# Attention with top-64 scores: transposes ahead of the second count, marks on ScalarE, a looped search, and a reordered flag

## The chip, the cores and the metric

The kernel runs on one core of a Trainium2 chip. The metric is the device time of one execution in microseconds (us). A core has five engines with their own instruction streams: TensorE (PE; its weight loads are PEld in the profile), VectorE (DVE), ScalarE (ACT), GpSimd (POOL) and SyncE (SP), which issues the transfers. They meet only at semaphores.

## The reference

Eight sequences of 1024 rows and 256 features pass through one attention layer and one feed-forward-like layer, each with a layer norm in front and a residual behind:

```python
q = rope((x @ Wq.T) as 16 heads of 64);  k, v = 4 heads of 64, each shared by 4 query heads; k = rope(k)
scores = einsum('bhqd,bhkd->bhqk', q, k) / sqrt(64), causal
threshold = top_k(scores, 64)[..., -1:]          # the 64th largest of each row
scores = where(scores < threshold, -1e30, scores)
out = softmax(scores) @ v;  x = x + out @ Wo.T
# second layer: 16 heads of 16, softmax over queries, two l2 norms, gelu, residual
```

Everything in the change lies in the first layer. What is costly there is the 64th largest score of every row, for 16 heads of 1024 rows.

## The kernel before

All engines loop over the 8 sequences (b) and inside over the 16 heads (j). Rows are cut into 8 tiles of 128; tile i has (i + 1) * 128 columns, because of the causal mask. Tile 0 is treated apart (`first_tiles`). For tiles 1 to 7 the 64th largest is found by guesses and counts, not by a full search.

In iteration j, VectorE works for two heads, j and j - 1:

- `take_variances(j)`, `first_guess(j)`: a threshold guess from the mean and the spread of the scores; ScalarE gives the square root (L735).
- `take_window(j - 1, i)`, three groups of tiles among the rest: the largest 16 of the tile with all scores above the limit removed (L1100, L1102, L1104).
- `rotate`: the rotary embedding of newly projected queries or keys, two multiplies out of PSUM (L959 with the cosine, L961 with the sine). GpSimd adds the two (`add_ropes`).
- `second_guess(j)`, `choose(j - 1)`, `third_guess(j)`: each guess needs a count from ScalarE; `third_guess` begins with L1047 and ends with the `limit` (L1092). `choose` picks the threshold out of the window and sums, per tile, which rows it found (`good`).
- every fourth head `add_out`: the output projection of a group of four heads is added (L1190).
- `take_out(j - 2)`: the values of head j - 2 are scaled out of PSUM (L1175).
- `search_again(j - 1)`: a product on TensorE (`flags`, L490) has counted the rows found; VectorE copies it (`found`, L1139), loads it in a register and branches. For a tile with a row not found it searches fully: 8 maxima and 7 replacements (L1148, L1151, L1154), written out for each of the 7 tiles.
- `probabilities(j - 1, i)` (L1164), alternating with `take_scores(j + 1, i - 1)` (L977) and `take_moments` (L1010).

ScalarE's order is: square root, `count(j, 0)`, `take_some(j - 2, ...)` for tiles 0 to 5 (it copies transposed probabilities out of PSUM, L718), `count(j, 1)`, `take_some` for tiles 6 and 7, the projection's transposes (`take_o1`, L728) every fourth head, `exponentials1(j - 1)` (L706), `count(j, 2)`. A count is one Sign pass a tile with a running sum (L699).

GpSimd removes the scores above the limit for head j, tile by tile, in two operations (`take_off`): a comparison times a very negative number (L875), and an addition (L878).

TensorE's order is: `flags(j - 1)`, `scores(j + 1)` (L479), transposes of tiles 0 and 1 of head j - 1 (L499), the early projections of the next group (`project_early`, L439), then value products (`values`, L512) alternating with the transposes of tiles 2 to 7, and every fourth head `project_out` (L532, L543). Two PSUM slots carry the scores, projections and flags in turn, two more the transposes. Two lines hold the order that matters for ScalarE and for TensorE:

```python
for i in range(2, ST):
    turn_probs(j - 1, i)
    values(j - 1, i - 1)
```

## Time and profile before

| what | value |
|---|---|
| median of 3 runs | 10494.04 us (10490.47 to 10498.48) |
| profiled execution, its time | 10494.72 us |
| profiled execution, its span | 10492.6 us |
| VectorE busy | 7596.6 us, 72% of the span |
| TensorE busy | 6750.4 us, 64% |
| ScalarE busy | 5431.2 us, 52% |
| GpSimd busy | 4156.5 us, 40% |

The span is what lies between the first and last instruction of the profiled execution; its time holds a little more. Busy shares are means over a kernel with two very different layers. One sequence is an eighth of the span, and its attention part lies in front of its feed-forward part. The heads named in the rows below are those of the third sequence. A row of the waits names the waiting engine and line, the releaser, the total, how many there were and the longest.

### The profile page before, as it was taken

What the parts mean: (1) busy time and instruction counts of PE and PEld (TensorE: products, weight loads), DVE (VectorE), ACT (ScalarE), POOL (GpSimd) and SP (SyncE); (2) the same over time, 40 slices, a digit from 0 to 9 for tenths busy, and PEclk for the clock granted to TensorE, in tenths of its full rate; (3) what the DMA queues carried; (4) which work ended last, traced back from release to release, by engine and by line L of the source; (5) the groups of instructions that cost most, each with busy time, mean ns of one, the idle gap of its engine ahead of it and who ended that gap; (6) DMA issues with size and microseconds to landing.
All of it is one profiled execution on the core that took longest, in us unless ns stands there. A gap on an engine that the chain in (4) does not pass through costs nothing. (4 is left out here: it accounts for less than half of the span.)

```text
span 10492.6 us, 118413 instructions
## 1 busy us (share of the span) xinstructions
PE 6750.4 (64%) x30080; PEld 4263.2 (41%) x30080; DVE 7596.6 (72%) x17598; ACT 5431.2 (52%) x11120; POOL 4156.5 (40%) x2383
## 2 busy tenths in 40 slices
PE   5665757567566676566656666666675766656766
PEld 3444235452344523445235441444523545234552
DVE  7777667866777667776677766777766876677766
ACT  4554645446444564455645546444564555644546
POOL 4544055440544405444045530544404544054530
PEclk7777877768767787777877678776687777876768
DMA  0000100001000010000100001000010000100001
GB/s 23 5 5 2 65 17 5 5 2 65 16 5 5 4 63 16 5 5 5 63 16 5 5 14 64 5 5 5 2 65 17 5 5 4 63 16 5 5 11 60
DMA packets 99737, 199.13 MB, mean 19 GB/s; under 512 B 7568, under 2 KB 24336, under 8 KB 98832
## 3 DMA queue, kind: packets, MB, share of 16 engines
q1 hardware_dynamic: 98832, 189.50, 5.2%
q8 instruction: 270, 4.42, 0.2%
q14 instruction: 635, 5.20, 0.2%
HBM read 113.98 MB, written 75.50 MB: 18 GB/s over the span
## 5 line engine op out<-in xcount | busy, mean ns | idle before, releaser
L875 POOL TENSOR_SCALAR big<-big,limit 128x256 f32<-128x256 f32 (+6 forms) x896 | 2309.7, 2578 | 2209.1 <-DVE limit L1092 2209.1
L699 ACT ACTIVATE sign<-big,guess 128x256 bf16<-128x256 f32 (+6 forms) x2688 | 2185.5, 815 | 473.0 <-DVE guess L1039 237.6
L479 PE MATMUL banks<-kT,qT 128*128 128x512 f32 (+3 forms) x3072 | 1531.0, 631 | 955.6 <-DVE big L977 875.1
L512 PE MATMUL banks<-v,probT 128*128 128x64 f32 x9216 | 1642.9, 348 | 576.1 <-ACT probT L718 576.1
L512 PEld LDWEIGHTS banks<-v,probT 128*128 128x128 f32 x9216 | 1618.5, 268 | 645.9 <-ACT probT L718 401.9
L1284 DVE TENSOR_REDUCE nmax<-banks 128x1 f32<-128x1024 f32 x1024 | 1216.7, 1216 | 303.4 <-PE banks L609 296.8
L878 POOL TENSOR_TENSOR big<-big 128x256 f32<-128x256 f32 (+6 forms) x896 | 1403.0, 1566 | 74.7
L735 ACT ACTIVATE spread<-mean_var 128x7 f32<-128x7 f32 x128 | 26.6, 208 | 2593.5 <-DVEq L1026 2593.5
L1164 DVE SCALAR_TENSOR_TENSOR big<-big,thr 128x128 f32<-128x128 f32 (+7 forms) x1024 | 1057.2, 1048 | 348.1 <-issue 344.0
L479 PEld LDWEIGHTS banks<-kT,qT 128*128 128x128 f32 x3072 | 629.2, 238 | 1577.3 <-DVE big L977 1069.6
L789 ACT ACTIVATE big<-banks,nmax 128x1024 f32<-128x1024 f32 x1024 | 1127.8, 1112 | 239.5 <-PE banks L622 187.5
L499 PE MATMUL banks<-ident,big 128*128 128x128 f32 x4608 | 890.2, 340 | 487.6 <-ACT probT L718 402.8
L718 ACT ACTIVATE probT<-banks 128x512 f32<-128x512 f32 (+3 forms) x1536 | 690.3, 483 | 715.1 <-PE banks L499 715.1
L439 PE MATMUL banks<-xnT,w 128*128 128x512 f32 x1536 | 805.7, 686 | 375.6 <-DVE big L977 367.6
L609 PE MATMUL banks<-big 128*128 128x512 bf16 x2048 | 652.2, 409 | 466.6 <-ACT big L789 240.3
L499 PEld LDWEIGHTS banks<-ident,big 128*128 128x128 f32 x4608 | 715.4, 189 | 546.8 <-ACT probT L718 419.1
L898 POOL TENSOR_TENSOR vscaled<-big,rinv 128x64 f32<-128x64 f32 x256 | 74.8, 292 | 2155.2 <-DVE rinv L1279 2155.2
L977 DVE TENSOR_SCALAR_CACHE_REDUCE big<-banks 128x128 f32<-128x128 f32 (+7 forms) x1024 | 769.1, 751 | 100.2 <-PE banks L482 94.4
L1100 DVE MAX8 window<-big 128x8 f32<-128x256 f32 (+6 forms) x896 | 732.2, 817 | 119.2 <-POOL big L878 66.0
L1104 DVE MAX8 window<-big 128x8 f32<-128x256 f32 (+6 forms) x896 | 741.9, 828 | 30.9
L1102 DVE MATCH_REPLACE8 big<-window,big 128x256 f32<-128x256 f32 (+6 forms) x896 | 725.2, 809 | 0.0
L706 ACT ACTIVATE big<-big,nbias 128x128 f32<-128x128 f32 (+7 forms) x1024 | 695.5, 762 | 1.4
(126 smaller groups left out, 8019.5 us busy)
## 6 DMA issues: line engine op xcount, KB each, us to landing
q_stack<-big SPq DMA_DIRECT2D x128, 256.0 KB, 2.6
k_stack<-big SPq DMA_DIRECT2D x128, 256.0 KB, 2.9
big<-q_stack SPq DMA_DIRECT2D x128, 256.0 KB
big<-k_stack SPq DMA_DIRECT2D x128, 256.0 KB
w<-in_w SPq DMA_DIRECT2D x32, 832.0 KB, 4.6
x_in<-in_x SPq DMA_DIRECT2D x8, 1024.0 KB, 7.7
wo<-in_wo SPq DMA_DIRECT2D x32, 256.0 KB, 2.9
out<-acc SPq DMA_DIRECT2D x8, 1024.0 KB, 5.4
```

The costliest lines, as they stand in the source:

```text
L439: last = nc.tensor.matmul(score[s_slot(*use)][:, m * HALF:(m + 1) * HALF], w1[:, c, w:w + P], xnT[:, c, n * HALF:(n + 1) * HALF], start=(c ...
L479: nc.tensor.matmul(score[s_slot(*use)][:, a:e], qT[:, h // 2, i * P:(i + 1) * P], kT[:, h % 2, a:e], start=True, stop=(e < n))
L499: last = nc.tensor.transpose(turn[t_slot(*use)][:, (m % 4) * P:(m % 4 + 1) * P], tile(expo, i)[:, m * P:(m + 1) * P], ident[:, :])
L512: last = nc.tensor.matmul(pv[j % 2][:, i * DH:(i + 1) * DH], probT[:, i % 2, m, :], v1[:, j // GH % 2, m, :], start=(m == 0), stop=(m == i))
L699: nc.scalar.activation(sign[:, n % 2, 0:(i + 1) * P], xs(j, i), ACT.Sign, bias=guess[:, j % 2, m, i:i + 1], accum_out=signs[:, j % 2, m, i ...
L789: nc.scalar.activation(exp2[:, t % EXPS, :], score2[t % RING2][:, :], ACT.Exp, bias=nmax2[:, t:t + 1], accum_out=sum2[:, t:t + 1]).then_in ...
L875: nc.gpsimd.tensor_scalar(tile(rest, i), xs(j, i), limit[:, j % 2, i:i + 1], REMOVED, ALU.is_gt, ALU.mult).then_inc(over_ready, 1)
L878: nc.gpsimd.tensor_tensor(tile(rest, i), tile(rest, i), xs(j, i), ALU.add).then_inc(z_done, 1)
L977: nc.vector.tensor_scalar(xs(j, i), score[s_slot(*use)][:, 0:(i + 1) * P], 1.0, None, ALU.mult, ALU.max, accum_out=rowmax[:, j % 2, i:i + ...
L1104: nc.vector.max(window[:, i - FIRST, 8:16], r).then_inc(topz_done, 1)
L1164: nc.vector.scalar_tensor_tensor(out=tile(expo, i), in0=xs(j, i), scalar=thr[:, j % 2, i:i + 1], in1=tile(expo, i), op0=ALU.is_ge, op1=ALU ...
L1284: nc.vector.tensor_reduce(nmax2[:, t:t + 1], score2[t % RING2][:, :], AX.X, ALU.max, negate=True).then_inc(nmax2_ready, 1)
```

## The change

`rotate` multiplies cosine and sine in one 1024-wide operation against one table `trig`; the semaphore of the multiply is gone, and its readers wait for the PSUM slot's. In GpSimd's removal, tile 1 keeps its two operations (`mark_first`). For tiles 2 to 7 ScalarE writes Relu(2^27 * (score - limit)) (`lift_over`, between the exponentials and the third count), and GpSimd subtracts that from the score. A row whose threshold is not above zero counts as not found in those tiles. ScalarE copies the transposes of tiles 6 and 7 ahead of the second count. VectorE copies the flag (`take_flags`) ahead of `take_out`, and computes tile 0's probabilities ahead of the register load. The full search copies its tile first and runs its seven rounds as a loop. The factor of the third guess is clamped at 0.85 instead of 1.

```diff
-                        sp.wait_ge(rope_mul, b * (2 * len(R_USES)) + 2 * (R_AT["q", g - 1, 1, 1] + 1))
+                        use = ("q", g - 1, 1, 1)
+                        sp.wait_ge(freed[s_slot(*use)], s_before(b, *use) + (1 + ONE))
...
+                def lift_over(j):
+                    act.wait_ge(lift_ready, per_head(b, j) + 1)
+                    act.wait_ge(topz_done, b * (HEADS * LATER) + (j * LATER + TOPZ0))
+                    for i in range(FIRST + 1, ST):
+                        nc.scalar.activation(tile(rest, i), xs(j, i), ACT.Relu, bias=lift[:, j % 2, i:i + 1],
+                                             scale=LIFT).then_inc(over_ready, 1)
...
-                        take_some(j - 2, range(2, ST - 2))
+                        take_some(j - 2, range(2, ST))
                     if j < HEADS:
                         count(j, 1)
-                    if j >= 2:
-                        take_some(j - 2, range(ST - 2, ST))
                     if j > GH and j % GH == 2:
                         take_o1(j // GH - 1)
                     if 1 <= j <= HEADS:
                         exponentials1(j - 1)
                     if j < HEADS:
+                        lift_over(j)
                         count(j, 2)
...
+                def mark_first(j):
+                    nc.gpsimd.tensor_scalar(tile(rest, FIRST), xs(j, FIRST), limit[:, j % 2:j % 2 + 1], REMOVED,
+                                            ALU.is_gt, ALU.mult).then_inc(mark_ready, 1)
+                    pool.wait_ge(mark_ready, per_head(b, j) + 1)
+                    nc.gpsimd.tensor_tensor(tile(rest, FIRST), tile(rest, FIRST), xs(j, FIRST),
+                                            ALU.add).then_inc(z_done, 1)
+
                 def take_off(j, some):
                     for i in some:
-                        nc.gpsimd.tensor_scalar(tile(rest, i), xs(j, i), limit[:, j % 2, i:i + 1], REMOVED,
-                                                ALU.is_gt, ALU.mult).then_inc(over_ready, 1)
-                        pool.wait_ge(over_ready, b * (HEADS * LATER) + (n + 1))
-                        nc.gpsimd.tensor_tensor(tile(rest, i), tile(rest, i), xs(j, i),
-                                                ALU.add).then_inc(z_done, 1)
+                        n = j * (LATER - 1) + i - FIRST - 1
+                        pool.wait_ge(over_ready, b * (HEADS * (LATER - 1)) + (n + 1))
+                        nc.gpsimd.tensor_tensor(tile(rest, i), xs(j, i), tile(rest, i),
+                                                ALU.subtract).then_inc(z_done, 1)
...
-                        nc.vector.tensor_tensor(rope[:, k % 2, 0, :], score[s_slot(*use)][:, 0:HALF],
-                                                cos[:, n * HALF:(n + 1) * HALF], ALU.mult).then_inc(rope_mul, 1)
-                        nc.vector.tensor_tensor(rope[:, k % 2, 1, :], score[s_slot(*use)][:, HALF:S],
-                                                sin[:, n * HALF:(n + 1) * HALF], ALU.mult).then_inc(rope_mul, 1)
-                        dve.wait_ge(rope_mul, b * (2 * len(R_USES)) + 2 * (k + 1))
-                        dve.sem_inc(freed[s_slot(*use)], 1)
+                        nc.vector.tensor_tensor(rope[:, k % 2, :, :].rearrange("p a s -> p (a s)"), score[s_slot(*use)][:, :],
+                                                trig[:, n, :], ALU.mult).then_inc(freed[s_slot(*use)], 1)
...
-                    nc.vector.tensor_scalar(change[:, 2, LT], change[:, 4, LT], 0.0, 1.0, ALU.max,
+                    nc.vector.tensor_scalar(change[:, 2, LT], change[:, 4, LT], 0.0, DAMPED, ALU.max,
...
-                    nc.vector.tensor_scalar(limit[:, p, LT], guess[:, p, 2, LT], -1.0, None,
+                    nc.vector.tensor_scalar(lift[:, p, LIFTED], guess[:, p, 2, LIFTED], LIFT, None,
+                                            ALU.mult).then_inc(lift_ready, 1)
+                    nc.vector.tensor_scalar(limit[:, p:p + 1], guess[:, p, 2, LT][:, 0:1], -1.0, None,
                                             ALU.mult).then_inc(limit_ready, 1)
...
+                    nc.vector.scalar_tensor_tensor(out=picks[:, LIFTED], in0=thr[:, p, LIFTED], scalar=0.0,
+                                                   in1=picks[:, LIFTED], op0=ALU.is_gt,
+                                                   op1=ALU.mult).then_inc(vec_step, 1)
...
-                                nc.vector.max(top8[:, 0, :], x).then_inc(redo_step, 1)
-                                for r in range(1, ROUNDS):
-                                    dve.wait_ge(redo_step, 2 * r - 1)
-                                    nc.vector.match_replace(w, top8[:, r - 1, :], x if r == 1 else w,
-                                                            REMOVED).then_inc(redo_step, 1)
-                                    dve.wait_ge(redo_step, 2 * r)
-                                    nc.vector.max(top8[:, r, :], w).then_inc(redo_step, 1)
...
+                                nc.vector.tensor_copy(w, x).then_inc(redo_step, 1)
+                                dve.wait_ge(redo_step, 1)
+                                nc.vector.max(top8[:, 0, :], w).then_inc(redo_step, 1)
+                                dve.wait_ge(redo_step, 2)
+                                with dve.Fori(1, ROUNDS) as _:
+                                    nc.vector.match_replace(w, top8[:, 0, :], w, REMOVED).then_inc(redo_step, 1)
+                                    dve.wait_ge(redo_step, 3)
+                                    nc.vector.max(top8[:, 0, :], w).then_inc(redo_step, 1)
+                                    dve.wait_ge(redo_step, 4)
+                                    dve.sem_inc(redo_step, -2)
...
+                    if j >= 1:
+                        take_flags(j - 1)
                     if j >= 2:
                         take_out(j - 2)
                     if j >= 1:
+                        dve.wait_ge(vec_step, thr_at)
+                        probabilities(j - 1, 0)
                         search_again(j - 1)
-                        dve.wait_ge(vec_step, thr_at)
                         for i in range(ST + 1):
-                            if i < ST:
+                            if 0 < i < ST:
                                 probabilities(j - 1, i)
```

## Rows read from the trace of the kernel before

**Rows 1.** Waits: who waited for whom; total us, times, longest.

```profile
ACT spread L735 <- DVEq L1026: 2593.5, 120, 46.1
DVE acc L1190 <- PE banks L543: 444.2, 64, 16.9
DVE shared L1175 <- PE banks L512: 383.8, 95, 8.9
DVE big L1164 <- issue: 353.8, 124, 4.9
DVE top L1148 <- issue: 113.0, 22, 7.1
DVE window L1100 <- POOL big L878: 66.0, 40, 2.7
```

**Rows 2.** Groups by line: busy us, mean ns | idle before, releaser.

```profile
L699 ACT ACTIVATE sign<-big,guess 128x256 bf16<-128x256 f32 (+6 forms) x2688 | 2185.5, 815 | 473.0 <-DVE guess L1039 237.6 <-DVE guess L1089 147.5 <-DVE guess L1063 85.8
L878 POOL TENSOR_TENSOR big<-big 128x256 f32<-128x256 f32 (+6 forms) x896 | 1403.0, 1566 | 74.7
L1164 DVE SCALAR_TENSOR_TENSOR big<-big,thr 128x128 f32<-128x128 f32 (+7 forms) x1024 | 1057.2, 1048 | 348.1 <-issue 344.0 <-DVEq L1159 3.9
```

**Rows 3.** Stretches, head 7: length, busy PE, PEld, DVE, ACT, POOL, PEclk, DMA, GB/s.

```profile
3092.80:3098.00 5.20, 0.04 (x2) 0.03 (x1) 5.10 (x7) 5.20 (x13) 0.00 (x0) 0.88 0.00 0
3099.70:3106.20 6.50, 6.50 (x34) 6.38 (x32) 4.67 (x20) 6.21 (x11) 1.14 (x1) 0.50 0.02 4
```

**Rows 4.** ScalarE's timeline in head 7: start us, us, instruction.

```profile
3089.51 0.87 ACT L718 ACTIVATE probT<-banks 128x512 f32<-128x512 f32 x2 [0.63 <-PE banks L499]
...
3097.35 0.94 ACT L718 ACTIVATE probT<-banks 128x512 f32<-128x512 f32 x2
...
3100.59 1.28 ACT L706 ACT_TABLE_LOAD   x1
```

**Rows 5.** TensorE's timeline in head 7, last value products.

```profile
3099.73 6.50 PE L512 MATMUL banks<-v,probT 128*128 128x64 f32 x30
```

**Rows 6.** VectorE's timeline in head 7; in brackets idle before, releaser.

```profile
3087.37 0.69 DVE L959 TENSOR_TENSOR rope<-banks,cos 128x512 f32<-128x512 f32 x1 [0.42 <-DVE rope L961]
3087.98 0.68 DVE L961 TENSOR_TENSOR rope<-banks,sin 128x512 f32<-128x512 f32 x1
...
3102.97 0.16 DVE L1047 SCALAR_TENSOR_TENSOR excess<-signs,search 128x7 f32<-128x7 f32 x1
...
3104.56 0.17 DVE L1092 TENSOR_SCALAR limit<-guess 128x7 f32<-128x7 f32 x1
...
3106.27 0.69 DVE L1175 TENSOR_TENSOR shared<-banks,prinv 128x512 f32<-128x512 f32 x1 [1.44 <-PE banks L512]
...
3110.72 0.35 DVE L1164 SCALAR_TENSOR_TENSOR big<-big,thr 128x128 f32<-128x128 f32 x1 [3.70 <-issue]
```

**Rows 7.** VectorE's timeline in head 13, first probabilities.

```profile
3472.06 0.35 DVE L1164 SCALAR_TENSOR_TENSOR big<-big,thr 128x128 f32<-128x128 f32 x1 [1.43 <-issue]
```

**Rows 8.** VectorE's timeline in head 4, third guess and values.

```profile
2896.48 0.17 DVE L1047 SCALAR_TENSOR_TENSOR excess<-signs,search 128x7 f32<-128x7 f32 x1 [1.70 <-ACT sign L699]
...
2905.29 0.69 DVE L1175 TENSOR_TENSOR shared<-banks,prinv 128x512 f32<-128x512 f32 x1 [7.02 <-PE banks L512]
```

**Rows 9.** Timeline of head 6: the projection's products and their addition.

```profile
3039.42 7.17 PE L543 MATMUL banks<-wo,shared 128*128 128x256 f32 x32 [0.73 <-ACTq L730]
...
3043.28 1.22 DVE L1190 TENSOR_TENSOR acc<-banks,acc 128x1024 f32<-128x1024 f32 x1 [11.94 <-PE banks L543]
```

**Rows 10.** VectorE's timeline in head 5, a full search of tile 7.

```profile
2969.62 1.23 DVE L1148 MAX8 top<-big 128x8 f32<-128x1024 f32 x1 [7.14 <-issue]
...
2972.21 1.23 DVE L1154 MAX8 top<-work 128x8 f32<-128x1024 f32 x1
```

**Rows 11.** VectorE's timeline: probabilities of tile 7, heads 5 and 7.

```profile
2999.35 1.27 DVE L1164 SCALAR_TENSOR_TENSOR big<-big,thr 128x1024 f32<-128x1024 f32 x1
...
3121.51 2.40 DVE L1164 SCALAR_TENSOR_TENSOR big<-big,thr 128x1024 f32<-128x1024 f32 x1
```

More of the change, by code:

```diff
@@ L56 @@
 COUNTS = 3
+DAMPED = 0.85
+LIFT = 2.0 ** 27
 WINDOW = 16
@@ L184, in build @@
         found = sb("found", [1, ST], mybir.dt.int32)
-        limit = sb("limit", [P, 2, ST])
+        limit = sb("limit", [P, 2])
+        lift = sb("lift", [P, 2, ST])
         thr = sb("thr", [P, 2, ST])
@@ L215, in build @@
         LT = slice(FIRST, ST)
+        LIFTED = slice(FIRST + 1, ST)
         quantile, inv_density, half_aim, rank0 = [search[:, n * ST:(n + 1) * ST] for n in range(4)]
@@ L272, in build @@
         over_ready = sem("over_ready")
+        mark_ready = sem("mark_ready")
         limit_ready = sem("limit_ready")
+        lift_ready = sem("lift_ready")
         z_done = sem("z_done")
@@ L353, in _ @@
         def _(sp):
-            for dst, src in ((cos, cos_d), (sin, sin_d), (ident, ident_d), (mask, mask_d), (search, search_d)):
+            for dst, src in ((ident, ident_d), (mask, mask_d), (search, search_d)):
                 sp.dma_start(dst[:, :], src).then_inc(consts_in, 16)
-            for dst, src in ((wff, wff_d), (wqk2, wqk2_d), (wv2, wv2_d), (wo2, wo2_d)):
+            for dst, src in ((trig, trig_d), (wff, wff_d), (wqk2, wqk2_d), (wv2, wv2_d), (wo2, wo2_d)):
                 sp.dma_start(dst[:, :, :], src).then_inc(consts_in, 16)
@@ L889, in _ @@
                     hold(pool)
-                    take_off(j, range(FIRST, ST))
+                    mark_first(j)
+                    take_off(j, range(FIRST + 1, ST))
                 pool.wait_ge(raw_ready, b * (N_RAW + 2) + N_RAW + 2)
@@ L1130, in choose, with take_flags @@
                     nc.vector.tensor_reduce(good[:, 0:1], good[:, LT], AX.X, ALU.add).then_inc(good_ready, 1)
-                    nc.vector.tensor_reduce(thr[:, p, LT], picked[:, :, :], AX.X, ALU.add).then_inc(vec_step, 1)
-                    return step()
+                    return steps[0]
+                def take_flags(j):
+                    use = ("flags", j)
+                    dve.wait_ge(filled, s_use(b, *use) + 1)
+                    nc.vector.tensor_copy(found[:, :], score[s_slot(*use)][0:1, 0:ST]).then_inc(freed[s_slot(*use)], 1)
                 def search_again(j):
@@ L1137, in search_again @@
                     use = ("flags", j)
-                    dve.wait_ge(filled, s_use(b, *use) + 1)
-                    nc.vector.tensor_copy(found[:, :], score[s_slot(*use)][0:1, 0:ST]).then_inc(freed[s_slot(*use)], 1)
                     dve.wait_ge(freed[s_slot(*use)], s_before(b, *use) + (1 + ONE))
@@ L1341 @@
     sin = np.tile((np.sin(emb) * sign).T, (2, 1)).astype(f32)
+    trig = np.stack([cos.reshape(P, 2, HALF), sin.reshape(P, 2, HALF)], 2).reshape(P, 2, 2 * HALF)
     ident = np.eye(P, dtype=f32)
@@ L1361 @@
     arrays = {"x": arr("L0_attn_x"), "w1": w1, "wo1": wo1, "wqk2": wqk2, "wv2": wv2, "wo2": wo2, "wff": wff,
-              "rope_cos": cos, "rope_sin": sin, "identity": ident, "causal": mask, "search": search}
+              "rope": trig, "identity": ident, "causal": mask, "search": search}
     arrays = {n: np.ascontiguousarray(a) for n, a in arrays.items()}
```

24 lines of the change are left out of this document (11 added, 13 removed).

## The prediction

> **What bounds the kernel now.** I read the table of waits first, then the costliest groups, then the timelines of one sequence's heads, engine by engine, and last the busy time and clock of short stretches.
>
> VectorE sets the pace of the attention part. ScalarE waits for it before each head's square root, 2593.5 us in 120 waits, 21.6 us each [rows 1]. While head 7's windows run, VectorE is busy 5.10 of 5.20 us [rows 3]. So three things cost time: VectorE's own work, its waits, and what stretches its instructions. Its waits stand in the table: 383.8 us at `take_out` for TensorE's last value products, 444.2 us at `add_out` for the output projection, 353.8 us ahead of the probabilities with nothing released ("issue"), 66.0 us for GpSimd's marked scores [rows 1].
>
> The wait at `take_out` has its cause on ScalarE. ScalarE copies tile 5 of the transposes at 3089.51, then does the second count, and returns to tiles 6 and 7 at 3097.35 [rows 4]. TensorE idles meanwhile, busy 0.04 of 5.20 us; its granted clock is 0.88 over that stretch and 0.50, the lower of its two levels, for the 30 value products behind it, which took 6.50 us and end at 3106.23 [rows 3, 5]. VectorE made the limit at 3104.56, waited 1.44 us, and took the values at 3106.27 [rows 6].
>
> Behind `take_out` comes the flag. From the end of the copy into `found` to the first probabilities VectorE stands 3.70 us in head 7, yet 1.43 us in head 13 [rows 6, 7]: the copy's completion, one register load, a compare, and a jump over seven unused searches; only the long ones hold more than that.
>
> **The change, part by part.** The sum is made against the profiled execution, 10494.7 us (span 10492.6 and 2.1 around it); the median shown is 10494.0, and about 0.2% is what a measurement of this kernel can tell from no change.
>
> *Transposes ahead of the second count.* Tiles 6 and 7 take ScalarE 3.24 us (3097.35 to 3100.59, the table load) [rows 4]. Moved ahead, they start near 3090.4 plus about 0.5 us for TensorE's tile, so the second count, seven passes of 0.815 us [rows 2], ends near 3099.9 instead of 3097.35. The third guess read it at 3102.97 [rows 6]: no wait in such a head. The values end some 5.7 us sooner, so 1.44 us goes. The exponentials start when they did, since ScalarE's work before them is only reordered.
> Heads 4, 8, 12 and 15 rotate nothing in front, so VectorE comes early: in head 4 it waited 1.70 us for the count and 7.02 us for the values [rows 8]. There the count is now 3.3 us later. Head 2 I put at 1.4 us of such a wait. So 383.8 us goes and 32 x 3.3 + 8 x 1.4 = 117 us comes: **-267**. Late next in these heads is the count; behind the waiting third guess stand `take_flags`, `take_out` and the probabilities.
> Heads 6, 10 and 14 wait 11.94 us and more for the projection, whose 32 products took 7.17 us [rows 9]. Its transposes need the values (5.7 us sooner) and ScalarE behind the count (3.3 us later, then one tile of transposes): 4.9 us sooner. If TensorE falls to half clock in the shorter pause now left ahead of the products, up to 7.2 us come back. I take 4.0 us, 24 heads: **-96** (bounds -118 to +55).
>
> *Flag ahead, values and first probabilities before its load.* `take_flags` needs only the flag product, which follows the values on TensorE. Behind it now stand the values' multiply (0.69 us) and tile 0's probabilities (0.35 us) [rows 6], so about 1 us of copy, load and jump runs under work. The looped search holds one round instead of seven, so the jump is over roughly half the code. Of 353.8 us in 124 waits (2.85 us each) I leave 1.0 us each: **-230**. Bounds: nothing left but 0.1 us (-341), or all of it (0). I take 1.0, because in the search's row a jump over one tile's search with its register load costs 7.14 / 8 = 0.89 us [rows 10], and the load is the part that tile 0 covers.
> The long gaps exceed the short by 2.27 us [rows 6, 7]. The Trainium skill, Runtime: NRT & Kernel Launch, section Instruction fetch mechanics, says that a taken branch whose target lies outside the two blocks now held must fetch the target first. The trace agrees in having two sizes; by that rule shorter code brings the long size down to the short one by itself, and the term would be nearer -300 (0.4 us left of each).
>
> *One-operation rotation.* A unit now is 0.61 to the second start, 0.68, and 0.42 idle behind its own semaphore [rows 6]: 1.71 us. One 1024-wide operation from PSUM with two inputs took 1.22 us [rows 9]. Two units a head save 0.7 us (the second's end hides part). Of nine heads that rotate, six are on the path (head 2 waits for the count, 6 and 10 for the projection): 48 x 0.7: **-34**. Bounds 0 and -80. The first six units of a sequence wait for TensorE: nothing. The frees are counted by the slot instead of the multiply; nothing waits longer.
>
> *Relu marks.* GpSimd loses six of its seven two-step tiles' compare passes and ScalarE gains six Relu passes, below the sign pass's 0.815 us: about 4.8 us, between the exponentials and the third count. Cover: the 21.6 us a head that ScalarE idles. If that cover were gone it would cost 4.8 x 128 = 614 us. VectorE's windows need the last tile some 20 us after the limit; Relu and six subtractions (mean of the seven, 1.566 us [rows 2]) end near 14 us after it (both estimates from these rows): hidden. Behind the marks, which wait for `lift`, ScalarE has the third count and the next square root queued; GpSimd, waiting for marks, has the next rope additions. Nothing needs any of these for ten us more. In head 1, where the windows follow the limit at once, 66.0 us of waits for GpSimd go [rows 1], but the square root now stands behind six marks on ScalarE and gives about 5 of each 8.2 us back: **-20**.
>
> *Port.* The probabilities' instruction is stretched when GpSimd works: 2.40 us against 1.27 us clean at 1024 wide [rows 11]. Clean forms run from 0.35 to 1.27 us, mean 0.81, times 1024 = 829 us, against 1057.2 us busy [rows 2, 6, 11]: 228 us of stretching. Now the subtractions stand closer together, right where the probabilities run, but there is less GpSimd work. Bounds: all 228 us go; or each of six probabilities a head waits for a whole subtraction (6 x 1.57 x 128 = 1203, less 228, +975). I take **0**: between them the probabilities alternate with score copies, which let GpSimd through, as today.
>
> *VectorE's added operations.* One 0.08 us step for `lift`, one dependent step of 0.2 us for the sign of the threshold (nearest rows: the chain from the third guess's start to its limit is eight dependent steps in 1.6 us [rows 6]): 0.3 x 96 heads that do not wait, **+29**. Bounds 0 and +60.
>
> *Looped search.* It ran 22 times [rows 1]. New per run: a copy, at most a pass of the search (1.23 us at 1024 wide [rows 10]), taken 1.0; seven loop turns, between 0 and 0.89 us, taken 0.2: **+53** (bounds 0 to +164). The clamp at 0.85 and the test thr > 0 may change how many tiles search; no row tells the direction, so I keep 22. One run costs about 21 us: 15 passes near 1.07 us (1.23 us at the widest) and 5.1 us of jumps (113.0 us over 22) [rows 1, 10].
>
> The other table layout loads the same bytes: 0.
>
> **Sum:** -267 - 96 - 230 - 34 - 20 + 0 + 29 + 53 = -565, so 10494.7 - 565 = 9930 us.
>
> **The rivals.**
> *The jump stays long* and the load is not hidden. For it: the sequencer may finish the load only when the engine is idle. Against: the short gaps of head 13. Without the term of 230: 10160 us. Chance 0.15.
> *ScalarE becomes what VectorE waits for in every head.* If tiles 6 and 7 take 2 to 3 us more for TensorE's pace, the third guess waits 3.3 us in the 88 other heads too: +290, 10220 us. For it: head 4's 1.70 us shows the count near the path. Against: 3 us of slack in head 7. Chance 0.12.
> *The clamp changes the number of searches.* Eleven fewer: 9700 us (chance 0.15 for eight or more fewer). Eleven more: 10160 us (0.08 for eight or more extra, of which 0.03 for over 27 extra, parity).
> *The loop's turns stall.* If every backward jump cost the 2.27 us of a long one, 7 x 22 x 2.27 = 350 us: 10280. Chance 0.03.
> *The port decides, and the kernel is slower.* The subtractions come back to back exactly under the probabilities. At the upper bound +975: 10900 us. It decides from 565 / 128 = 4.4 us of further stretching a head, on today's 1.8. Against: two engines that alternate wait for part of an instruction, not all. Chance 0.05. The Trainium skill, SBUF — State Buffer, section Who interferes with whom, has a VectorE instruction with two SBUF inputs and a reading GpSimd instruction shut each other out for a whole instruction; the 2.40 us row agrees, and by that rule the bound above is what the worst alignment costs.
>
> **How the numbers follow.** The forecast keeps 0.42; its own range is 9820 to 10050. The range 9690 to 10240 takes in the fewer searches and the stalls that stay; the port and many more searches are left outside. Faster 0.91, within 0.2% 0.02, slower 0.07 (port, and searches past parity).
>
> **What would show it.** The wait at `take_out` gone, one for the count at the third guess in heads 4, 8, 12, 15; the issue gap ahead of the second tile's probabilities near 1 us; the projection 4 us sooner; TensorE's last 30 products at clock 1.00; GpSimd's compare 128 times; the searches counted. Wrong would be: gaps still of 3.7 us, probabilities stretched over 4 us a head, or a search count far from 22.

## The result, and the profile after

| | time, median | ratio to before, 95% interval | profiled span |
|---|---|---|---|
| before, runs beside the changed kernel | 10496.26 us | 1 | 10492.6 us |
| changed kernel | 9962.83 us (9938.73 to 9964.62) | 0.9484 [0.9467, 0.9502] | 9960.4 us |

The forecast was 9930 us, the sum of its terms -565 us; the span fell by 532 us. The time is near the forecast, but two terms are far off with opposite signs and mostly cancel: a new wait for a count, which the waits show first, and the number of full searches.

The waits of the changed kernel (who waited for whom: us in total, times, longest); [rows 1] are their counterparts:

```profile
ACT spread L747 <- DVEq L1039: 1709.5, 120, 47.7
DVE acc L1216 <- PE banks L547: 308.1, 64, 7.8
DVE excess L1060 <- ACT sign L703: 303.3, 58, 9.4
DVE shared L1201 <- PE banks L516: 70.1, 8, 8.8
DVE work L1173 <- issue: 61.8, 14, 6.0
DVE big L1190 <- ACT big L710: 45.0, 72, 0.7
DVE big L1190 <- issue: 35.5, 42, 4.6
DVE window L1115 <- POOL big L887: 14.8, 8, 1.9
```

The wait for a count, in the kernel before:

```profile
DVE excess L1047 <- ACT sign L699: 41.7, 38, 1.9
```

`take_out`'s wait (L1201) fell from 383.8 to 70.1 us; the eight that stay are the last head of each sequence. The projection's fell by 136 us, the stand ahead of the probabilities from 348.1 to 84.3 us. Against that the wait for a count rose from 41.7 to 303.3 us; all but 9.6 us of it is the third guess waiting for the second count (the 9.6 are the second guess in each sequence's first head). The full search runs 14 times instead of 22. ScalarE still waits 1709.5 us for VectorE.

The groups (busy us, mean ns, idle before); [rows 2] are their counterparts:

```profile
L1190 DVE SCALAR_TENSOR_TENSOR big<-big,thr 128x128 f32<-128x128 f32 (+7 forms) x1024 | 1087.8, 1069 | 84.3 <-ACT big L710 45.0 <-issue 35.5 <-DVEq L1185 3.5
L894 POOL TENSOR_TENSOR big<-big 128x384 f32<-128x384 f32 (+5 forms) x768 | 1544.3, 2045 | 340.2 <-ACT big L718 340.2
L718 ACT ACTIVATE big<-big,lift 128x384 f32<-128x384 f32 (+5 forms) x768 | 606.6, 871 | 118.1 <-DVE lift L1105 118.1
L976 DVE TENSOR_TENSOR rope<-banks,trig 128x1024 f32<-128x1024 f32 x192 | 227.1, 1214 | 144.1 <-PE banks L443 143.0
L997 DVE COPY firsts<-big 64x128 f32<-64x128 f32 x128 | 162.7, 1271 | 4.0
```

The last line's counterpart in the kernel before:

```profile
L984 DVE COPY firsts<-big 64x128 f32<-64x128 f32 x128 | 73.9, 577 | 4.0
```

The probabilities are 31 us dearer, and `set_aside`'s copy, which puts aside the scores for the search of tile 0, took 1271 ns on average, 577 before. One such copy, in head 9 of the fourth sequence, VectorE's timeline and GpSimd's beside it (start, us):

```profile
4332.78 0.63 DVE L1190 SCALAR_TENSOR_TENSOR big<-big,thr 128x256 f32<-128x256 f32 x1 [0.66 <-ACT big L710]
...
4345.86 2.24 DVE L997 COPY firsts<-big 64x128 f32<-64x128 f32 x1
```

```profile
4334.65 13.36 POOL L894 TENSOR_TENSOR big<-big 128x384 f32<-128x384 f32 x6 [1.53 <-ACT big L718]
```

GpSimd's six subtractions end at 4348.01, the copy at 4348.10: it lasts until GpSimd is done. All 128 copies fit that: 58 took 0.22 us, each while GpSimd stood idle; the other 70 took 2.0 to 2.2 us, and each ended within 0.09 us of the end of a GpSimd operation. The first row of VectorE shows the gap ahead of tile 1's probabilities, 0.66 us where [rows 6] had 3.70.

Where the count is late, short stretches tell (length, busy PE, PEld, DVE, ACT, POOL, PEclk, DMA, GB/s): the pause ahead of the value products and the products, in head 8 of the fourth sequence (first two lines) and head 9 (last two). PEclk is TensorE's granted clock, 1.00 its full speed; half clock below means 0.50:

```profile
4250.90:4254.70 3.80, 0.00 (x0) 0.00 (x0) 3.66 (x8) 3.80 (x10) 0.00 (x0) 0.50 0.00 0
4254.70:4270.70 16.00, 15.98 (x78) 15.98 (x79) 12.26 (x26) 5.52 (x13) 0.00 (x0) 0.50 0.01 2
4306.60:4312.60 6.00, 4.09 (x10) 1.52 (x8) 5.77 (x12) 5.95 (x16) 0.00 (x0) 1.00 0.00 1
4312.60:4324.20 11.60, 11.53 (x105) 11.45 (x105) 11.21 (x16) 7.64 (x21) 2.53 (x2) 1.00 0.22 76
```

TensorE's and VectorE's rows for head 8:

```profile
4254.72 0.69 PE L516 MATMUL banks<-v,probT 128*128 128x64 f32 x2 [7.17 <-ACT probT L730]
```

```profile
4276.80 0.17 DVE L1060 SCALAR_TENSOR_TENSOR excess<-signs,search 128x7 f32<-128x7 f32 x1 [9.24 <-ACT sign L703]
```

In head 8 TensorE stands 7.17 us until ScalarE brings the first tiles; the granted clock is at 0.50 and stays there for 16 us of transposes and products. ScalarE, busy 5.52 us of those 16, takes the tiles at that pace and only then counts; the third guess waits 9.24 us. In head 9 TensorE was still projecting shortly before, its clock is 1.00, the same work takes 11.6 us, and nobody waits.

In heads without a search, from one head's `nbias` (the first operation of `take_variances`) to the next, the odd heads 3 to 11 took 50.5 to 52.2 us before (one took 47.5) and take 47.3 to 47.5 now; heads 4 and 8 took 58.1 to 60.6 and take 52.3 to 52.9 with a short wait for the count, 57.9 to 58.0 with a long one.

### The profile page after: what moved, and what is told of

Its sections match the earlier page's. It is cut to its first block and busy times, and to the rows that moved or that the text cites. A ratio compares the mean times of both kernels' runs of the same rounds, so it can differ in the third digit from the quotient of the medians.

```text
span 9960.4 us, 118118 instructions
## 1 busy us (share of the span) xinstructions
PE 6379.5 (64%) x30080; PEld 3879.7 (39%) x30080; DVE 7548.3 (76%) x17492; ACT 6028.8 (61%) x11888; POOL 2246.9 (23%) x1615
## 5 line engine op out<-in xcount | busy, mean ns | idle before, releaser
L516 PE MATMUL banks<-v,probT 128*128 128x64 f32 x9216 | 1322.5, 298 | 629.4 <-ACT probT L730 629.4
L894 POOL TENSOR_TENSOR big<-big 128x384 f32<-128x384 f32 (+5 forms) x768 | 1544.3, 2045 | 340.2 <-ACT big L718 340.2
L516 PEld LDWEIGHTS banks<-v,probT 128*128 128x128 f32 x9216 | 1294.8, 219 | 699.7 <-ACT probT L730 492.9
L1190 DVE SCALAR_TENSOR_TENSOR big<-big,thr 128x128 f32<-128x128 f32 (+7 forms) x1024 | 1087.8, 1069 | 84.3 <-ACT big L710 45.0
L747 ACT ACTIVATE spread<-mean_var 128x7 f32<-128x7 f32 x128 | 26.8, 210 | 1709.5 <-DVEq L1039 1709.5
L503 PE MATMUL banks<-ident,big 128*128 128x128 f32 x4608 | 813.0, 318 | 71.5 <-DVE big L1190 71.5
L884 POOL TENSOR_SCALAR big<-big,limit 128x256 f32<-128x256 f32 x128 | 146.5, 1144 | 2933.2 <-DVE limit L1107 2933.2
L503 PEld LDWEIGHTS banks<-ident,big 128*128 128x128 f32 x4608 | 666.1, 179 | 115.0 <-DVE big L1190 90.1
L718 ACT ACTIVATE big<-big,lift 128x384 f32<-128x384 f32 (+5 forms) x768 | 606.6, 871 | 118.1 <-DVE lift L1105 118.1
```

The source lines that it names most:

```text
L503: last = nc.tensor.transpose(turn[t_slot(*use)][:, (m % 4) * P:(m % 4 + 1) * P], tile(expo, i)[:, m * P:(m + 1) * P], ident[:, :])
L516: last = nc.tensor.matmul(pv[j % 2][:, i * DH:(i + 1) * DH], probT[:, i % 2, m, :], v1[:, j // GH % 2, m, :], start=(m == 0), stop=(m == i))
L894: nc.gpsimd.tensor_tensor(tile(rest, i), xs(j, i), tile(rest, i), ALU.subtract).then_inc(z_done, 1)
L1190: nc.vector.scalar_tensor_tensor(out=tile(expo, i), in0=xs(j, i), scalar=thr[:, j % 2, i:i + 1], in1=tile(expo, i), op0=ALU.is_ge, op1=ALU ...
```

## The experiments

Each time is a median, and every ratio is to the kernel before, on the same chip. Only the change named differs from the changed kernel, unless said. All of them compute the whole result.

**The limit of the step, undone.**

```
-DAMPED = 0.85
+DAMPED = 1.0
```

> The changed kernel with the third guess clamped at 1 again instead of 0.85, and nothing else. Theory A (the clamp decides how many tiles are searched): 22 full searches instead of 14, eight more at about 21.6 us each (302 us over 14 in the trace of after), so 9962.8 + 170 = 10135 us, within 40 us. Theory B (the sign test or the marks did it, the clamp nothing): 14 searches and 9963 us, within 20 us.

Measured: 10131.43 us, 0.9649 [0.9620, 0.9678], 0.0165 above the changed kernel's 0.9484 or some 173 us, 21.6 us for each of eight searches. Its waits:

```profile
DVE work L1173 <- issue: 92.5, 22, 6.1
```

22 searches, in the same heads as in the kernel before: the limit took the eight away, not the test `thr > 0`.

**The limit alone, in the kernel before.**

```
-change[:, 2, LT], change[:, 4, LT], 0.0, 1.0, ALU.max
+change[:, 2, LT], change[:, 4, LT], 0.0, 0.85, ALU.max
```

> The kernel before with one number changed: the third guess's step is limited to 0.85 instead of 1.0. Theory A (the limit alone decides how many tiles are searched again, and a search costs its 20.7 us wherever it is): 14 searches instead of 22 and 8 times 20.7, about 165 us less than the kernel before: ratio 0.984, between 0.981 and 0.987. Theory B (the test of the threshold's sign or the new order takes searches away too): between 15 and 22 searches and a ratio above 0.988.

Measured: 10357.8 us, 0.9877 [0.9862, 0.9892], some 129 us less, between the two theories' ratios; 14 searches, which only theory A has:

```profile
DVE top L1148 <- issue: 73.7, 14, 7.2
```

Of theory A's 165 us about 36 are missing. The profile is of the fastest execution, 10340.1 us, whose span is 155 us shorter than that of the kernel before: the lines of the search fall by 159 us, and the probabilities' line is 31 us dearer (1088.1 us against 1057.2). The 14 searches lie in heads that also searched among the 22, and every other experiment with the limit at 0.85 searches in the same heads. Only the changed kernel's own profile has 14 in partly other heads; why stays open.

**Tiles 6 and 7 behind the second count again.**

```
-                        take_some(j - 2, range(2, ST))
+                        take_some(j - 2, range(2, ST - 2))
                     if j < HEADS:
                         count(j, 1)
+                    if j >= 2:
+                        take_some(j - 2, range(ST - 2, ST))
```

> The changed kernel with the transposes of tiles 6 and 7 behind the second count again. Theory A (the order pays because the values' wait is longer than the count's, and the count's wait of 303 us comes from TensorE at half clock feeding these two tiles late): the count's wait falls below 60 us, the wait at the values rises from 70 to some 400 us, the projection's wait from 308 to some 440 us, and the time is 9962.8 + 200 = 10160 us, between 10100 and 10230. Theory B (the order is nearly neutral, since the count's new wait eats what the values gave back): 9963 to 10010 us.

Measured: 10273.29 us, 0.9786 [0.9761, 0.9811], about 317 us above the changed kernel and 43 beyond theory A's range. Its waits, and two groups:

```profile
DVE acc L1218 <- PE banks L547: 441.1, 64, 15.0
DVE found L1161 <- PE banks L494: 325.9, 96, 7.1
```

```profile
L1192 DVE SCALAR_TENSOR_TENSOR big<-big,thr 128x128 f32<-128x128 f32 (+7 forms) x1024 | 1391.3, 1367 | 78.4 <-issue 76.0 <-DVEq L1187 2.4
L999 DVE COPY firsts<-big 64x128 f32<-64x128 f32 x128 | 28.6, 223 | 4.0
```

The wait for the values is back, now at the flag, and the projection's 441 us; the count's falls to 35.6 us. On waits alone (+306 at the flag, +133 at the projection, -268 at the count) the old order loses 171 us, near theory A's 200. The rest is stretching, that is, instructions that take longer than their clean time: the probabilities, which start later behind the flag's wait, cost 303 us more, the copy 134 less. So beside the other parts of the change the new order saves more than its waits. The old order does not bring that stretching by itself: the kernel before has it too, and its probabilities took 1057.2 us.

**The seven rounds of the search written out.**

```
-nc.vector.tensor_copy(w, x).then_inc(redo_step, 1)
...
-with dve.Fori(1, ROUNDS) as _:
-    nc.vector.match_replace(w, top8[:, 0, :], w, REMOVED).then_inc(redo_step, 1)
...
+for r in range(1, ROUNDS):
...
+    nc.vector.match_replace(w, top8[:, r - 1, :], x if r == 1 else w,
+                            REMOVED).then_inc(redo_step, 1)
...
```

> The changed kernel with the seven rounds of the full search written out again; the flag and tile 0 stay ahead of the load. Theory A (two things shortened the gap, and the long jump's 2.27 us needs the shorter code): the gap returns at 2.0 to 2.7 us ahead of tile 1 in about 75 of the 106 heads without a search, 75 x 2.2 = 165 us, less about 25 us for 14 searches that lose their copy and loop turns: 10100 us, between 10060 and 10140. Theory B (the load ahead hides all of it): gaps stay below 1 us, 9930 to 9960 us.

Measured: 10060.75 us, 0.9578 [0.9551, 0.9606], some 99 us more, at the lower end of theory A's range.

```profile
L1190 DVE SCALAR_TENSOR_TENSOR big<-big,thr 128x128 f32<-128x128 f32 (+7 forms) x1024 | 1175.6, 1155 | 292.3 <-issue 179.2 <-ACT big L711 110.5 <-DVEq L1185 2.5
```

The gaps come back, about 3.0 us in most heads and 0.7 or less in heads 8 to 11: idle time at this line is 208 us more, and the probabilities are stretched 88 us more. Some two thirds of that is repaid: the loop's copies and turns are gone, the copy aside costs 53 us less, and the count is waited for 50 us less.

What fills the long gaps stands in the traces, in the queues that fetch instructions. From the profile of the changed kernel and from this one (packets, MB, share of 16 engines):

```profile
q14 instruction: 547, 4.48, 0.1%
q14 instruction: 635, 5.20, 0.2%
```

The two kernels differ in VectorE's code alone, and the second fetches 88 packets more. It has 89 gaps of 2.0 to 3.3 us ahead of its probabilities, and in each of them a packet of 8192 bytes starts on this queue, but in none of its 31 gaps of 0.2 to 1.2 us. In the kernel before it is 65 of 66 gaps of 3.3 to 4.2 us. So the long jump waits for its code.

**Flag and load as before, loop kept.**

```
-                    if j >= 1:
-                        take_flags(j - 1)
                     if j >= 2:
                         take_out(j - 2)
                     if j >= 1:
+                        take_flags(j - 1)
+                        search_again(j - 1)
                         dve.wait_ge(vec_step, thr_at)
-                        probabilities(j - 1, 0)
-                        search_again(j - 1)
                         for i in range(ST + 1):
-                            if 0 < i < ST:
+                            if i < ST:
```

> The changed kernel with the flag's copy behind the values and tile 0's probabilities behind the load again; the search stays a loop. Theory A (the jump is short with the loop, and only copy, load and compare are exposed): a gap of 1.4 us ahead of tile 0 in 106 heads against 0.4 to 0.7 us now, and tile 0 no longer under it: 106 x 1.0 = 106 us, 10070 us, between 10030 and 10110. Theory B (the jump stays long without cover): gaps of 3.7 us in most heads, 106 x 3 = 318 us, 10280 us.

Measured: 10061.4 us, 0.9590 [0.9561, 0.9618], some 111 us more, as theory A had it.

```profile
L1190 DVE SCALAR_TENSOR_TENSOR big<-big,thr 128x128 f32<-128x128 f32 (+7 forms) x1024 | 1066.1, 1057 | 174.8 <-ACT big L710 115.1 <-issue 57.1 <-DVEq L1185 2.5
```

1.4 us stand in most heads (1.1 in heads 2, 11 and 12): the short jump with its load uncovered. Neither half alone removes the gap; the loop takes the long jump, the order the load.

**Marks on GpSimd again.**

```
-                        lift_over(j)
+   nc.gpsimd.tensor_scalar(tile(rest, i), xs(j, i), lift[:, j % 2, i:i + 1], REMOVED,
+                           ALU.is_gt, ALU.mult).then_inc(over_ready, 1)
...
-nc.vector.tensor_scalar(lift[:, p, LIFTED], guess[:, p, 2, LIFTED], LIFT, None,
+nc.vector.tensor_scalar(lift[:, p, LIFTED], guess[:, p, 2, LIFTED], -1.0, None,
...
-nc.gpsimd.tensor_tensor(tile(rest, i), xs(j, i), tile(rest, i), ALU.subtract)
+nc.gpsimd.tensor_tensor(tile(rest, i), tile(rest, i), xs(j, i), ALU.add)
```

> The marks of all eight tiles go back to GpSimd as in the kernel before (compare, then add), and the lift's sign is as there; all else is the changed kernel. Theory A (the marks were off the path on either engine; only head 1's windows wait for them, and the port is as much used by the one as by the other): GpSimd busy about 4150 us instead of 2247, waits at the windows back to about 66 us, time 9980, between 9940 and 10010. Theory B (moving the marks to ScalarE was worth a large part of the 532 us by freeing the port): probabilities and copies stretched by over 100 us more, time 10060 or above. Theory C (packing the subtractions under the probabilities cost time through the port): the copy aside falls back to about 75 us, the probabilities' line to about 1050, and time is 9900 or below.

Measured: 9986.12 us, 0.9509 [0.9490, 0.9529]; GpSimd busy 4214.0 us. Theory A's time, but not its wait at the windows; the interval overlaps the changed kernel's.

```profile
DVE window L1116 <- POOL big L895: 110.8, 62, 2.7
```

The windows wait 111 us more, where theory A had some 50, and one small step of the guess is stretched by 93. Theory C's rows came near, though not its time: the copy aside costs 68 us less (94.3) and the probabilities 33; the wait for the count is 43 less. Moving the marks is worth some 26 us, within what these runs can tell.

**The second count spread among the last transposes.**

```
-                def count(j, m):
+                def count(j, m, some=range(FIRST, ST)):
...
-                        take_some(j - 2, range(2, ST))
-                    if j < HEADS:
-                        count(j, 1)
+                        take_some(j - 2, range(2, ST - 2))
+                    for at, some in ((ST - 2, (1, 2)), (ST - 1, (3, 4, 5)), (ST, (6, 7))):
+                        if j < HEADS:
+                            count(j, 1, some)
+                        if j >= 2 and at < ST:
+                            take_some(j - 2, (at,))
```

> The second count's seven sign passes are spread among the last transposes: tiles 2 to 5 are taken, two passes, tile 6, three passes, tile 7, two passes. The changed kernel takes tiles 2 to 7 and then does all seven passes; there the third guess waits for the count 303 us in 58 waits, 9.4 us or so in the even heads. Theory A (in even heads ScalarE stands idle because TensorE, at half clock behind its pause, hands it tiles 6 and 7 late; passes that need no tile of TensorE fill that time): the wait at the third guess falls below 120 us, the wait for the values stays under 120 us, time 9840, between 9790 and 9890. Theory B (ScalarE has so much work ahead of the count's end that it isn't idle there): the wait stays near 300 and the values come later, time 9960 or above, up to 10050. A third way: tile 7 now comes so late in odd heads that TensorE pauses long enough to run the value products at half clock there too; then the value products' busy time goes back from 1322 towards 1640 us and the wait at the flag's first use rises by about 3 us a head in 48 heads, which would bring the time to about 9980.

Measured: 9804.89 us, 0.9336 [0.9321, 0.9352], in theory A's range by time, not by its wait:

```profile
L1063 DVE SCALAR_TENSOR_TENSOR excess<-signs,search 128x7 f32<-128x7 f32 x256 | 58.5, 228 | 174.9 <-ACT sign L703 174.6
L1193 DVE SCALAR_TENSOR_TENSOR big<-big,thr 128x128 f32<-128x128 f32 (+7 forms) x1024 | 1208.0, 1188 | 78.7 <-issue 52.9 <-ACT big L710 23.4 <-DVEq L1188 2.4
```

The count's wait falls by 129 us, to 174.6 where less than 120 was expected, the projection's by 38, the copy by 84; the probabilities cost 120 more. ScalarE did have idle time there that the passes could fill; that the probabilities pay because the exponentials and marks behind the count move, and GpSimd's subtractions with them, is argued and was not tried.

**The copy aside early.**

```
                                 if i == ST - 1 and j % 2 == 0:
-                                    first_tiles(j)
-                                if i == ST - 1 and j % 2 == 1:
-                                    set_aside(j + 1)
+                                    first_tiles(j, aside)
                                 take_scores(j + 1, i - 1)
+                                if i == 1:
+                                    aside = set_aside(j + 1)
...
```

> The copy that sets a head's first tile aside for the exact search of tile 0 is issued right behind the first tile's score copy instead of behind the last probabilities. In the changed kernel it took 162.7 us over all cores of its 1271 rows against 73.9 before, and its 128 long ones last as long as GpSimd's last subtraction. Theory A (the copy is only held up because it starts under the last subtraction): its line falls to 40 us or less, the rows of the other VectorE lines stay within 30 us, time 9860, between 9830 and 9890. Theory B (whatever VectorE instruction of two SBUF operands comes first under that subtraction is held instead, so that the stretching only changes its place): the line falls but the score copies or the search's first instruction gain as much, time 9950 to 9970.

(The row that this expectation reads is of 128 copies of 1271 ns on average; the long ones among them are 70.)

Measured: 9737.06 us, 0.9271 [0.9255, 0.9287], some 224 us less, twice what theory A had.

```profile
L997 DVE COPY firsts<-big 64x128 f32<-64x128 f32 x128 | 70.4, 550 | 4.4
L1190 DVE SCALAR_TENSOR_TENSOR big<-big,thr 128x128 f32<-128x128 f32 (+7 forms) x1024 | 1055.2, 1037 | 87.8 <-ACT big L710 45.1 <-issue 36.4 <-DVEq L1185 2.4
DVE excess L1060 <- ACT sign L703: 252.0, 59, 9.4
```

The copy fell by 92 us, not to 40, and nothing else took it up, so theory B fails. The probabilities fell by 33, the wait for the scores by 29, and the count's wait by 51, as fewer heads had the long one. Why fewer is open: nothing in the edit touches TensorE. The count's wait lay between 254 and 327 us in four other experiments that leave ScalarE's and TensorE's order alone, so these 51 us need not come from the copy.

**Both together**, the last two edits at once.

> The spread second count and the early copy together. If both theories A hold they touch different waits and add up: 9962 less 120 less 100, about 9740, between 9680 and 9800. If the spread count gives nothing, as the copy early alone (about 9860); if neither gives anything, 9960.

Measured: 9758.45 us, 0.9292 [0.9277, 0.9307]: by theory A's number, but no better than the copy alone, so the two do not add. Against the copy alone the waits fall by 98 us at the count and 56 at the projection, and the probabilities rise by 157:

```profile
L1193 DVE SCALAR_TENSOR_TENSOR big<-big,thr 128x128 f32<-128x128 f32 (+7 forms) x1024 | 1211.9, 1192 | 82.3 <-issue 51.9 <-ACT big L710 24.4 <-DVEq L1188 2.4
```

**TensorE kept busy in its pause** (on top of the early copy).

```
+BUSY = {0: 3, 2: 7, 4: 3, 6: 7, 8: 3, 10: 7, 12: 12}
...
+def keep_busy(j):
...
+    for _ in range(BUSY.get(j, 0)):
+        nc.tensor.matmul(pv[j % 2], xnT[:, 0, 0:P], xnT[:, 0, 0:HALF], start=True, stop=True)
...
+keep_busy(j - 1)
 values(j - 1, 0)
```

The keys are the heads whose values are multiplied; VectorE takes these values two heads later, so it is its heads 2 to 14 whose waits they change.

> The kernel with the early copy, plus products that nobody reads: in the seven heads of a sequence where TensorE pauses 3.7 to 11.8 us ahead of its value products it multiplies 3, 7 or 12 times 128x512 into the bank that the value products then overwrite. The output is whole. With the early copy alone the third guess waited 254 us for the count; its heads with the value products spread over 19.3 to 19.8 us waited 5.8 to 9.4 us, those with 13.2 to 15.0 us waited 0.1 to 5.2, and the odd heads, where they take 11.6 us, waited nothing. Theory A (the granted clock, which falls in the pause, is what makes ScalarE's count late): the value products take about 11.6 to 13 us in all these heads, the wait for the count falls to about 90 us (about 1.8 us in heads 4, 8, 12 and 14, 3.9 in head 15, which is left as it was), the projection is waited for somewhat less, time 9570, between 9520 and 9630. Theory B (ScalarE's own passes make it late, and the clock only goes along): the wait stays above 200 us and time is 9720 to 9760. If the added products hold up the value products, slower than 9760.

Measured: 9626.11 us, 0.9174 [0.9161, 0.9186], some 102 us less than with the copy alone. Head 8 of the fourth sequence, pause and products, with the early copy alone and then kept busy:

```profile
4156.20:4160.00 3.80, 0.01 (x1) 0.01 (x1) 3.66 (x8) 3.80 (x10) 0.00 (x0) 0.50 0.00 0
4160.00:4176.00 16.00, 16.00 (x78) 16.00 (x79) 12.23 (x26) 5.52 (x13) 0.00 (x0) 0.50 0.01 2
```

```profile
4106.30:4110.10 3.80, 2.83 (x7) 0.95 (x5) 3.66 (x8) 3.80 (x10) 0.00 (x0) 1.00 0.00 0
4110.10:4122.20 12.10, 11.84 (x105) 11.47 (x105) 11.61 (x23) 8.17 (x22) 0.00 (x0) 1.00 0.01 3
```

```profile
DVE excess L1068 <- ACT sign L711: 152.7, 48, 9.2
```

105 transposes and products in 12.1 us at clock 1.00, against 78 in 16 at 0.50. Of the 56 heads treated, 53 now take 11.5 to 12.1 us for this work and wait 0 to 3.9 us; the other three take 18.1 to 18.6 and wait 7.8 to 8.1. The row misses theory A's 90 us by 63: head 15, left as it was, waits 9.2 us in three sequences (17 us more than forecast), those three heads wait about 6 us too long each, most others 2.3 instead of 1.8, and 9.5 us of the row are the second guess in the first heads. That the clock makes most of the count's lateness is thus shown: the 56 heads waited 213 us with the early copy alone and wait 95 now. This is also the fastest version found, 3.3% below the changed kernel.

**The rotation in two operations.**

```
-nc.vector.tensor_tensor(rope[...], score[s_slot(*use)][:, :], trig[:, n, :], ALU.mult)
+nc.vector.tensor_tensor(rope[:, k % 2, 0, :], score[...][:, 0:HALF], trig[:, n, 0:HALF], ALU.mult)
+nc.vector.tensor_tensor(rope[:, k % 2, 1, :], score[...][:, HALF:S], trig[:, n, HALF:S], ALU.mult)
+dve.wait_ge(rope_mul, b * (2 * len(R_USES)) + 2 * (k + 1))
+dve.sem_inc(freed[s_slot(*use)], 1)
```

> The changed kernel with the rotation in two operations of 512 columns each and the slot freed behind a wait for both, as in the kernel before; the tables stay in the new layout. Busy time and idle behind the own semaphore were 262 + 33 us before and 227 in the changed kernel, for 192 units of which 48 lie in the first head of a sequence. Theory A (a unit's 0.35 us show wherever VectorE isn't waiting for something else right behind): 34 to 68 us longer than the changed kernel, 9997 to 10031. Theory B (the rotations stand ahead of waits that take the difference up): within 15 us of 9963.

Measured: 9919.63 us, 0.9464 [0.9451, 0.9477]: not slower, so theory A fails; the interval overlaps the changed kernel's.

```profile
L977 DVE TENSOR_TENSOR rope<-banks,trig 128x512 f32<-128x512 f32 x192 | 131.4, 685 | 163.9 <-PE banks L444 132.7 <-DVE rope L979 30.1
L1065 DVE SCALAR_TENSOR_TENSOR excess<-signs,search 128x7 f32<-128x7 f32 x256 | 117.3, 458 | 272.4 <-ACT sign L704 255.9 <-DVE rope L979 16.3
```

The rotation's rows are dearer by 81 us (131.4 + 130.7 + 30.1 + 16.3 against 227.1). Yet heads 5, 9 and 13 are as long as in the changed kernel (47.5 to 47.8 us), heads 3, 7 and 11 only 0.8 longer, and the count's wait is 47 us less: 11 heads wait over 9 us instead of 14, and of heads 2, 6 and 10 six wait about 5 us instead of ten 5.9. Two kernels that differ this little thus differ by some tens of us in which heads fall to half clock: a term of 34 us can't be read from one pair.

## Why the prediction was right, and where it was wrong

The time lies in the forecast's own range, but in good part by luck, as terms that missed cancel; from the rows of the two profiles:

| term | predicted | by the rows |
|---|---|---|
| values' wait goes / count's wait comes | -384 / +117 | -314 / +262 |
| projection | -96 | -136 |
| gap ahead of the probabilities | -230 | -264 |
| rotation | -34 | -84 in its rows; not to be seen in time |
| head 1 and marks | -20 | -51 at the windows, +38 at the square root |
| port | 0 | +31 probabilities, +89 copy, about -51 in small steps of the guesses |
| added operations of VectorE | +29 | +44 |
| searches | +53 | -120 |

The rows sum to -556 (the first pair gives -52, head 1 -13, the port +69). Longer waits at the flag's copy (+25) and at the score copies (+20) make it -511; the rest of -532 lies in lines that moved less than 15 us each.

The luck has a size: the new wait for the count came out 145 us dearer than forecast, the searches 173 us cheaper. With the 22 searches that the forecast kept, the kernel takes 10131 us, 201 above the forecast and outside its own range. Fewer searches by eight or more was a rival with a chance of 0.15, and a count far from 22 stood among the signs of being wrong.

*Transposes ahead of the second count.* The mechanism holds: the old order brings the values' wait of 326 us back. The step that failed is the one that put the new wait for the count into 32 heads at 3.3 us and into head 2 at 1.4 us, 117 in all. Heads 4, 8, 12 and 15 gained 139 us where 106 was forecast, most of them near 4 us in all, seven at 9.2. Heads 2, 6, 10 and 14, for which 11 us stood in the sum, gained 121: 5.8 to 5.9 us in ten of the first three's heads, 9.4 in seven of head 14's eight. The forecast priced ScalarE's tiles at the pace of [rows 4], with 0.5 us for TensorE; in head 7 of the kernel before, the fall to half clock met products behind the count [rows 3], where the third guess did not see it. With the count behind all transposes, it does. So the sign "TensorE's last 30 products at clock 1.00" came in every odd head, but where the value products are spread over 19 us or more these 30 had a mean of 0.80 to 0.90. With TensorE kept busy heads 2, 6 and 10 wait nothing, and head 14 2.0 us in seven of eight sequences. The rival in which VectorE waits for ScalarE had the cause, TensorE's pace, but in every head; the odd ones have none of it. On the other side, taking all 384 us as gone overlooked that the last head of each sequence keeps its wait: 70 us stay.

*Gap.* Both halves were needed, as the sum had it; 0.66 us remain where 1.0 was left. With the loop alone the long gap is down to 1.4 us. The Trainium skill, Runtime: NRT & Kernel Launch, section Instruction fetch mechanics, says that a jump whose target is outside the code held must fetch it first; the trace agrees, as an instruction packet starts in 89 of 89 long gaps with the rounds written out. Those gaps are 3.0 us in most heads, but 0.7 or less in four, and mostly 0.3 to 0.7 with the loop.

*Projection.* Its own wait is 40 us better than the -96 of the sum, although its products fell partly to half clock, as the bound had it: in heads 6, 10 and 14 the 32 products took 9.5 to 10.2 us instead of 7.2. But in these heads the count's new wait, 104 us, stands in front of it: the delay of ScalarE that the term meant to include cost more than its 3.3 us.

*Searches.* The step "no row tells the direction, so I keep 22" was mis-sized: 14 ran, the rival's eight fewer. The copy was well sized, a turn cost twice what was taken: the lines of the search take 345.7 us for 14 where they took 466.2 for 22, 24.7 each instead of 21.2: 3.5 more against the 2.4 forecast (53 / 22), 1.0 for the copy and 0.41, where 0.2 stood, for each of six turns (seven stood there). Undone alone, the limit costs 173 us.

*Port.* 0 was forecast inside bounds of -228 to +975. The probabilities, on which the bounds stood, moved by 31 us; the loss came at an instruction that the argument did not look at, the copy aside. The Trainium skill, SBUF — State Buffer, section Who interferes with whom, lists copies among the operations that can need the ports shared with GpSimd, and says that whoever issues first holds them for the whole instruction. The trace agrees: 0.22 us while GpSimd was idle, and 2.0 to 2.2 us, until a GpSimd operation ended, in the other 70 copies.

*Rotation and marks.* Neither term is confirmed as time: undoing either gives an interval that overlaps the changed kernel's. The marks were sized too small, 0.87 us each where below 0.815 stood, and the subtractions took 2.05 us where 1.57 stood; both stayed hidden all the same, as the windows wait for GpSimd in head 1 alone (14.8 us).

## What to carry to other kernels

When the work behind a pause of TensorE becomes what an engine waits for, price it at the clock that the pause leaves, not at the clock of a row from another place. An instruction that moves against GpSimd's work has to be priced with every SBUF-to-SBUF neighbour, small copies included; issuing one such copy earlier came with 224 us here, of which its own line gave 92. A number that changes how often a branch is taken, such as the limit of 0.85, belongs in the sum with a bound to either side, as the price of one run is known.

## What the runs showed that was not expected

Three to twelve products that nobody reads, in pauses of 3.7 to 11.8 us, bought 102 us over 56 heads: TensorE only waited there, and in 53 of the heads the value products then ran at the speed of the odd heads. The same pause did not always have the same end: in the changed kernel 2.3 us ahead of head 10's products led to products spread over 11.6 us in three sequences and 19.6 to 19.7 in four, and with the early copy, 7.0 to 7.1 us ahead of heads 4, 8 and 12 led to products spread over 13.3 to 15.0 us in most heads and 19.5 to 19.8 in others. What decides between the two was not tried and stays open.
